# Feed-forward sums kept in PSUM banks and rescaled in place by quotients of group scales, in a transformer layer on eight cores

**Trace summary.** The page is one execution under the profiler, slowest core; times in us unless marked ns, Lnnn a source line. Parts: engine busy times, 40 slices in busy tenths (PEclk is TensorE's granted clock), DMA queues, the critical chain, the costliest instruction groups (busy, mean ns, idle before and its releaser), DMA issues.

```text
span 381.3 us, 8249 instructions; the slowest of 8 cores (375.9 to 381.3 us)
## 1 busy us (share of the span) xinstructions
PE 322.7 (85%) x2980; PEld 241.4 (63%) x2980; DVE 307.6 (81%) x739; ACT 238.9 (63%) x577; POOL 204.4 (54%) x189
## 2 busy tenths in 40 slices
PE   3957959999999899927989898989999898999780
PEld 1525837767766555415768677867777686778570
DVE  2688466768799650595799999999999999999975
ACT  4563422445586661123689888887978798898640
POOL 4006610553253231060248787878878787878763
PEclk9985988999999999975999999999999999999986
DMA  7997534045466549409800865684577458620003
GB/s 203 277 238 255 171 82 87 17 69 167 150 107 163 192 76 168 89 1 173 158 2 1 167 111 98 126 165 87 104 144 143 86 106 167 114 54 0 2 2 110
DMA packets 17543, 44.14 MB, mean 116 GB/s; under 512 B 2258, under 2 KB 10194, under 8 KB 15654
## 3 DMA queue, kind: packets, MB, share of 16 engines
q0 software_dynamic: 2016, 22.02, 30.9%
q1 hardware_dynamic: 15486, 21.59, 20.6%
HBM read 62.66 MB, written 2.97 MB: 172 GB/s over the span
## 4 chain that ended last, share of the span: by engine, by line
PE 40%; DVE 18%; DMA 16%; ACT 13%; issue 5%; SPq 4%; POOL 2%; POOLq 0%; DVEq 0%; ACTq 0%
PE bank L1139 12%; PE bank L1129 12%; ACT x_space L863 9%; DVE x_space L1444 8%; PE bank L909 6%; DMA q_turned<-rope_stage 4%; DMA x_space<-xT 3%; DMA k_turned<-rope_stage 3%; DMA w_in<-woT 2%; DMA q_stack<-q_turned 2%; DMA w_in<-w_second 2%; SPq L517 2%; PE bank L1006 2%; DVE rope_stage L1466 2%; DVE y L1366 2%
## 5 line engine op out<-in xcount | busy, mean ns | idle before, releaser
L1444 DVE SCALAR_TENSOR_TENSOR x_space<-bank,scales_in_sbuf,x_space 128x256 f32<-128x256 f32 x280 | 114.6, 470 | 5.0 <-PE bank L1129 4.5
L684 POOL TENSOR_TENSOR q_stack<-q_stack,x_space 128x512 f32<-128x512 f32 x81 | 104.0, 1298 | 6.0 <-ACT x_space L863 5.2
L863 ACT ACTIVATE x_space<-bank,scales_in_sbuf 128x256 f32<-128x256 f32 x218 | 86.4, 495 | 7.0 <-PE bank L1139 4.4
L684 POOL TENSOR_TENSOR k_stack<-x_space 128x512 f32<-128x512 f32 x28 | 35.5, 1269 | 47.6 <-ACT bank L863 30.2
L1129 PE MATMUL bank<-q_stack,wq_space 128*128 128x256 f16 x384 | 49.8, 273 | 0.0
L801 ACT ACTIVATE x_space<-bank 128x448 f32<-128x448 f32 (+1 forms) x48 | 24.8, 526 | 34.9 <-PE bank L992 19.2
L863 ACT ACTIVATE bank<-bank,ratios 128x256 f32<-128x256 f32 x112 | 45.1, 520 | 1.9 <-PE bank L1129 1.9
L1129 PEld LDWEIGHTS bank<-q_stack,wq_space 128*128 128x128 f16 x384 | 36.6, 98 | 5.4 <-DVE x_space L1444 0.2
L1466 DVE TENSOR_TENSOR rope_stage<-k_stack,rope_stage 128x256 f16<-128x256 f32 x28 | 35.3, 1259 | 1.0 <-ACT rope_stage L718 1.0
L1129 PE MATMUL bank<-q_stack,slot_space 128*128 128x256 f16 x256 | 34.5, 284 | 1.4 <-DVE q_stack L1409 1.4
L909 PE MATMUL bank<-x_space,wq_space 128*128 128x256 f16 x192 | 29.9, 288 | 5.5 <-DVE wq_space L1217 5.5
(11 more groups left out here) (116 smaller groups left out, 626.9 us busy)
## 6 DMA issues: line engine op xcount, KB each, us to landing
wq_space<-w POOLq DMA_DIRECT2D x6, 1536.0 KB, 12.5
slot_space<-w POOLq DMA_DIRECT2D x4, 1536.0 KB, 11.9
kv_space<-w POOLq DMA_DIRECT2D x4, 1536.0 KB, 12.2
w_in<-woT SPq DMA_DIRECT2D x8, 512.0 KB, 7.8
w_in<-w_late SPq DMA_DIRECT2D x8, 320.0 KB, 5.6
x_space<-xT SPq DMA_DIRECT2D x8, 256.0 KB, 6.1
w_in<-w_second SPq DMA_DIRECT2D x8, 256.0 KB, 6.8
w_in<-w_first SPq DMA_DIRECT2D x8, 192.0 KB, 6.1
```

Source lines behind the costliest of these rows:

```text
L684: nc.gpsimd.tensor_tensor(out, a, b, ALU.add).then_inc(pool_added, 1)
L863: return nc.scalar.activation(out, in_, ACT.Copy, scale=scale)
L1444: nc.vector.scalar_tensor_tensor(out=part, in0=source[:, half * T:(half + 1) * T], scalar=gate_scale(half, i, g), in1=part if n else first ...
```

**Old kernel.**

| what | value |
|---|---|
| time, median of 3 runs (lowest to highest) | 384.85 us (383.12 to 386.88) |
| span of the profiled execution, slowest core | 381.3 us |
| spans of the eight cores | 375.9 to 381.3 us |
| busy share of the span: PE, DVE, ACT, POOL | 85%, 81%, 63%, 54% |
| mean granted TensorE clock | 0.947 (die 0), 0.951 (die 1) |

**Task.**

```python
GROUP_SIZE = 128
H, I = 1024, 3584

def dequantize(imatrix, scales, zeros, group_size, out_dtype):
    rs = jnp.repeat(scales, group_size, axis=0)
    rz = jnp.repeat(zeros, group_size, axis=0)
    return ((imatrix.astype(rs.dtype) - rz.astype(rs.dtype)) * rs).astype(out_dtype)

def _L0_ffn_ref(x, gate_w, gate_z, gate_s, up_w, up_z, up_s, down_w, down_z, down_s):
    gate_proj = dequantize(gate_w, gate_s, gate_z, GROUP_SIZE, dt)
    up_proj = dequantize(up_w, up_s, up_z, GROUP_SIZE, dt)
    down_proj = dequantize(down_w, down_s, down_z, GROUP_SIZE, dt)
    gate = jax.nn.silu(jnp.dot(x, gate_proj))
    up = jnp.dot(x, up_proj)
    return jnp.dot(gate * up, down_proj)

x = _layernorm(x + attention(x, wq, wk, wv, wo))
x = _layernorm(x + _L0_ffn_ref(x, ...))
```

**Modification.** All eight groups of a tile now add up in one PSUM bank (a chain). After group g the bank is multiplied, in place, by the quotient of the scales of groups g and g + 1, and the next group's matmuls add on top; the last factor is the last scale, and the zero-point product is added to the same bank. Three banks take the tiles in turn. The four pairs of down outputs each have a bank of their own that lives through all 28 tiles, rescaled in place between tiles. Four of the eight rescalings of a tile are done by VectorE, each as one tensor_tensor over the whole bank, and four by ScalarE, each as two activations over half a bank; of the down banks VectorE takes three and ScalarE one. SiLU and the hidden product read the chain's bank. GpSimd splits the hidden values into halves and adds nothing. The orders of the three engines come from one table of places, in units of four matmuls, 13 to a tile. The quotients are made by VectorE before the last head group is normalised, ahead of the residual, where a smaller table of ratios was made after it. The memset of the accumulator goes.

```diff
-BANKS = 7
-LAG = 2
-BASE_GROUP = 0
-UNDER = {3: 4, 6: 7}
-ON_TOP = {top: g for g, top in UNDER.items()}
-FILL_ORDER = (0, 3, 1, 2, 6, 4, 5, "zero", 7)
-LATE_ZERO = 1
-H_BESIDE = 2
...
+CHAINS = (0, 1, 2)
+DOWN_BANKS = (3, 4, 5, 6)
+PAIRS_OUT = NT // 2
+PERIOD = 13
+LINK_AT = (0, 3.5, 8, 14, 18, 22.5, 27.5, 31)
+ZERO_AT = 35
+DOWN_AT = (41, 44.5, 51, 49)
+SUM_AT = 40.7
+GROUP_SUMS_AT = 7
+LINK_BY = ("act", "dve", "act", "act", "dve", "dve", "dve", "act")
+DOWN_BY = ("dve", "act", "dve", "dve")
+TAKEN_AFTER = 1.4
+DOWN_TAKEN_AFTER = 5.4
+SILU_AFTER, HIDDEN_AFTER, HALVES_AFTER = -0.3, 1.2, 3
...
+def fill_order():
+    events = [(GROUP_SUMS_AT, ("group_sums", 0, 0))]
+    for i in range(IT):
+        at = PERIOD * i
+        events += [(at + LINK_AT[g], ("link", i, g)) for g in range(GROUPS)]
+        events += [(at + ZERO_AT, ("zero", i, 0)), (at + SUM_AT, ("sum", i, 0))]
+        events += [(at + DOWN_AT[pair], ("down", i, pair)) for pair in range(PAIRS_OUT)]
+    return in_order(events)
+def engine_order(engine):
+    events = []
+    for i in range(IT):
+        at = PERIOD * i
+        events += [(at + LINK_AT[g] + TAKEN_AFTER, ("link", i, g)) for g in range(GROUPS) if LINK_BY[g] == engine]
+        if engine == "act":
+            events.append((at + ZERO_AT + SILU_AFTER, ("silu", i, 0)))
+        else:
+            events.append((at + ZERO_AT + HIDDEN_AFTER, ("hidden", i, 0)))
+        if i < IT - 1:
+            events += [(at + DOWN_AT[pair] + DOWN_TAKEN_AFTER, ("down", i, pair)) for pair in range(PAIRS_OUT) if DOWN_BY[pair] == engine]
+    if engine == "act":
+        events.append((GROUP_SUMS_AT + 4, ("group_sums", 0, 0)))
+    else:
+        events.append((GROUP_SUMS_AT + 5, ("group_sums", 0, 0)))
+    return in_order(events)
+FILLS = fill_order()
+FILLED = {fill: n + 1 for n, fill in enumerate(f for f in FILLS if f[0] in ("link", "zero", "down"))}
...
-        tmp = [both(x_space, n) for n in range(TMPS)]
-        resid_part = [view(x_space, n * 4 * T, 2 * T, F32) for n in range(2)]
-        final_part = [view(x_space, (TMPS + n) * 4 * T, 2 * T, F32) for n in range(2)]
-        first_part = [both(x_space, TMPS + n) for n in range(2)]
-        dve_part = [both(x_space, TMPS + 2 + n) for n in range(2)]
-        act_part = [both(x_space, TMPS + 4 + n) for n in range(2)]
-        gate_up = [both(k_stack, n) for n in range(2)]
-        silu = [both(k_stack, 2)[:, n, :] for n in range(2)]
-        hidden = [both(k_stack, 3)[:, n, :] for n in range(2)]
...
-            nc.gpsimd.memset(acc[:, :, :], 0.0).then_inc(acc_zeroed, 1)
-            pool.wait_ge(acc_zeroed, 1)
-            def add(out, a, b):
-                nc.gpsimd.tensor_tensor(out, a, b, ALU.add).then_inc(pool_added, 1)
-            def add_pair(i, pair):
-                pool.wait_ge(act_took, PLACE["down", i, pair][1] + 2)
-                wait(pool, pool_added, PAIR_ADDED[i, pair])
-                wait(pool, dve_took, PAIR_TOOK[i, pair])
-                add(acc[:, 2 * pair:2 * pair + 2, :], acc[:, 2 * pair:2 * pair + 2, :], tmp[TMP_AT[i, pair] % TMPS])
-            def join(i):
-                pool.wait_ge(act_took, PLACE["zero", i, 0][1] + 1)
-                pool.wait_ge(dve_took, PLACE["gate_up", i, DVE_GROUPS[-1]][1] + 2)
-                wait(pool, h_done, i - 1)
-                add(gate_up[i % 2], act_part[i % 2], dve_part[i % 2])
...
+            def halve_hidden(i):
+                pool.wait_ge(h_done, i + 1)
+                if i >= 2:
+                    pool.wait_ge(bank_full, max(filled("down", i - 2, pair) for pair in range(PAIRS_OUT)))
+                nc.gpsimd.tensor_copy(hs[0][i % 2], hidden[i % 2]).then_inc(h_hi, 1)
+                pool.wait_ge(h_hi, i + 1)
+                nc.gpsimd.tensor_tensor(hs[1][i % 2], hidden[i % 2], hs[0][i % 2], ALU.subtract).then_inc(h_lo, 1)
...
+            def scale_halves(b, by):
                 for half in range(2):
...
+                    part = bank[b][:, half * T:(half + 1) * T]
+                    last = nc.scalar.activation(part, part, ACT.Copy, scale=by[:, half:half + 1])
+                last.then_inc(act_took, 1)
+            def make_silu(i):
+                act.wait_ge(bank_full, filled("zero", i, 0))
+                wait(act, h_done, i - 1)
+                nc.scalar.activation(silu[i % 2], halves[chain(i)][:, 0, :], ACT.Silu, scale=1.0 / (X1_SCALE * S_SCALE)).then_inc(silu_done, 1)
...
+            for pair in (1, 2):
+                act.wait_ge(bank_full, filled("down", IT - 1, pair))
                 for half in range(2):
-                    copy_scaled(tmp[at % TMPS][:, half, :], bank[b][:, half * T:(half + 1) * T],
-                                down_scale(i, 2 * pair + half)).then_inc(act_took, 1)
...
+                    last = nc.scalar.activation(acc[:, 2 * pair + half, :], halves[DOWN_BANKS[pair]][:, half, :], ACT.Copy,
+                                                scale=down_scale(IT - 1, pair)[:, half:half + 1])
+                last.then_inc(acc_act, 1)
...
             def zero_points(i):
                 if i == 0:
                     pe.wait_ge(sums_set, 1)
                     pe.wait_ge(sz_copied, 96)
-                to = begin_bank("zero", i, 0)
+                taken(("link", i, GROUPS - 1), LINK_BY[GROUPS - 1])
                 for half in range(2):
-                    last = nc.tensor.matmul(to[:, half * T:(half + 1) * T], sz[0:GU_ROWS, half * INNER + i * P:half * INNER + (i + 1) * P],
-                                            sums[0:GU_ROWS, :], start=True, stop=True, skip_group_check=True)
+                    last = nc.tensor.matmul(halves[chain(i)][:, half, :], sz[0:GU_ROWS, half * INNER + i * P:half * INNER + (i + 1) * P],
+                                            sums[0:GU_ROWS, :], start=False, stop=True, skip_group_check=True)
                 last.then_inc(bank_full, 1)
-            def begin_bank(kind, i, which):
-                if EMPTIED[kind, i, which]:
-                    engine, taken = EMPTIED[kind, i, which]
-                    pe.wait_ge(dve_took if engine == "dve" else act_took, taken)
-                else:
+            def fill_group(i, g):
+                if g:
+                    taken(("link", i, g - 1), LINK_BY[g - 1])
+                elif i < len(CHAINS):
                     pe.wait_ge(resid_added, 2)
                     pe.wait_ge(resid_out, 2)
-                return bank[PLACE[kind, i, which][0]]
-            def fill_group(i, g):
-                if g in ON_TOP:
-                    to = bank[PLACE["gate_up", i, g][0]]
-                    pe.wait_ge(act_took, PLACE["gate_up", i, ON_TOP[g]][1] + 2)
                 else:
-                    to = begin_bank("gate_up", i, g)
+                    pe.wait_ge(h_done, i - len(CHAINS) + 1)
+                if g == 0 and i % 2 == 0:
+                    pe.wait_ge(slot_in[i // 2 % PAIRS], 16 * (i // 2 // PAIRS + 1))
                 for half in range(2):
                     for a in range(2):
-                        last = nc.tensor.matmul(to[:, half * T:(half + 1) * T], weights(i)[:, half * HID + g * P:half * HID + (g + 1) * P],
-                                                x1s[a][:, g, :], start=(g not in ON_TOP and half == 0 and a == 0), stop=(a == 1),
+                        last = nc.tensor.matmul(halves[chain(i)][:, half, :], weights(i)[:, half * HID + g * P:half * HID + (g + 1) * P],
+                                                x1s[a][:, g, :], start=(g == 0 and half == 0 and a == 0), stop=(a == 1),
                                                 skip_group_check=True)
                 last.then_inc(bank_full, 1)
             def fill_pair(i, pair):
-                to = begin_bank("down", i, pair)
+                if i:
+                    taken(("down", i - 1, pair), DOWN_BY[pair])
                 for half in range(2):
                     n = 2 * pair + half
                     for a in range(2):
-                        last = nc.tensor.matmul(to[:, half * T:(half + 1) * T], weights(i)[:, 2 * HID + n * P:2 * HID + (n + 1) * P],
-                                                hs[a][i % 2], start=(a == 0), stop=(a == 1), skip_group_check=True)
+                        last = nc.tensor.matmul(halves[DOWN_BANKS[pair]][:, half, :], weights(i)[:, 2 * HID + n * P:2 * HID + (n + 1) * P],
+                                                hs[a][i % 2], start=(i == 0 and half == 0 and a == 0), stop=(a == 1), skip_group_check=True)
                 last.then_inc(bank_full, 1)
...
+            for h, pairs in enumerate(((0, 1), (3, 2))):
                 for pair in pairs:
-                    if pair in down_pairs(IT - 1)[0]:
-                        pe.wait_ge(dve_took, PLACE["down", IT - 1, pair][1] + 2)
-                    else:
...
+            def scale_quotients():
+                dve.wait_ge(scales_in, 16)
+                for s in range(2):
+                    dve.wait_ge(rope_out[s], 16 * (len(ROPES) // 2))
```

(125 more changed lines are left out.)

161 lines of the change are left out of this document (37 added, 124 removed).

**Outcome.** Faster: a run takes 5.8% less time than it did.

The changed kernel took 362.5 us (median of four runs), the kernel before beside it 384.3 us (four runs). One run of the changed kernel fell in the chip's slower state (402.5 us) and is left out of the ratio; the median of the other three is 361.8 us. The ratio is 0.942, with a 95% interval of 0.936 to 0.947: 5.8% faster, some 22 us. The forecast was 371 us, with 362 to 384 as its range; 0.942 x 384.3 = 361.9 us lies just outside its lower edge, and the gain is 1.6 times the one forecast. The direction and the place of most of the gain were right, its size was not.

What follows compares the result with a forecast made beforehand. The prediction took the feed-forward block to be bound by the engines emptying the banks, not TensorE. From 384.85 us, - 18 (tiles) + 5.5 (filling and draining) - 1.5 (memset) gave about 371 us, range 362 to 384, 8 times in 10.

Steps and rivals of the forecast that it cites:

- VectorE is the bound before, TensorE can do a tile in 5.7 us: Feed-forward block before: VectorE busy all 40 us, a tile takes 6.5 us; TensorE's 52 matmuls unhindered would take 5.7 us.
- With seven full-bank products and one hidden product VectorE's load falls to 5.1 us, ScalarE's to 4.5 us, both under TensorE's 5.7: Feed-forward tile: VectorE's full banks at 0.64 us plus hidden product, ScalarE's ten half-bank rescalings at 0.40 us plus SiLU.
- 5.85 us per tile, since VectorE's queue will sometimes be late: Feed-forward tile: groups wait for rescalings in a close fit; 5.85 us per tile saves 28 x 0.65 = 18 us.
- allowance of 0.17 us per tile: Feed-forward tile: time added above TensorE's pace for rescalings that VectorE's queue delivers late, within the forecast 5.85 us.
- The worry: Feed-forward chains: each group waits for the rescaling before it, a round trip of about 0.44 + 0.8 us and handovers.
- The deeper pipeline costs 5 to 6 us more in filling and draining: Ends of the feed-forward block: a tile's last place is about 55, so filling and draining cost 15 us, not 9.
- The memset lies under a norm; 1.5 us on the path: Ahead of the feed-forward block: a norm of 3.4 us took 1.75 us without the memset; removing it saves 1.5 us.
- the larger table of quotients fits into VectorE's wait for the last attention values: Ahead of the feed-forward block: making the larger table on VectorE should fit into an existing wait; no time was charged.

**Why the forecast was right on the direction and wrong on the size.**

**The main cause.** GpSimd's additions are gone, and with them VectorE's waits beside them, so that the feed-forward block runs at TensorE's own pace. Before, a tile took 6.55 us and VectorE was busy in 80 of 80 us. With nothing changed but the size of GpSimd's three additions to the down sum per tile (1.29 us each before, 0.23 us with 4 of 256 tokens), the old kernel fell from 387.4 to 363.4 us and its block from 193.2 to 168.7 us, while all twelve bank passes of VectorE remained, at 0.47 us each. The two operations of VectorE with two SBUF operands gave back 1.18 us per tile: the low half of the hidden values went from 1.36 to 0.41 us, the product of gate and up from 0.64 to 0.41 us. That is more than the 6.55 - 5.68 = 0.87 us by which a tile had exceeded TensorE's time. In the trace of before each of these operations ends 0.28 to 0.30 us after an addition of GpSimd does, in every one of the 195 cases in 80 us of the eight cores: they were held until the addition was over. The changed kernel reaches the same 5.68 us per tile (52 matmuls of 0.109 us), and takes 362.5 us; it has neither the additions nor a VectorE operation of a tile with two SBUF operands. Moving the split of the hidden values to GpSimd alone, with its additions kept, did not do it: GpSimd was then busy 78.72 of 80 us and a tile took 6.4 us. One reserve stays: shrinking the additions also shortens GpSimd's own queue and its release of buffers, and no run parted this from the delay on VectorE; that VectorE was busy without a break before, and GpSimd 65 of 80 us, speaks for the latter.

The Trainium skill, "SBUF — State Buffer", section "Who interferes with whom", says that a VectorE instruction with two SBUF inputs contends with a GpSimd instruction that reads SBUF, while one with at most one SBUF input outside the two-port modes does not. The traces agree on both sides: 1.36 against 0.41 us for the first kind, 0.47 us with and without the additions for the passes that read a PSUM bank.

**"VectorE is the bound before, TensorE can do a tile in 5.7 us": right.** VectorE was busy in 40 of 40 us, though part of that was waiting beside GpSimd; TensorE now has none of 40 us idle, and the tile takes 5.68 us.

**"With seven full-bank products and one hidden product VectorE's load falls to 5.1 us, ScalarE's to 4.5 us, both under TensorE's 5.7": right, each a little too high.** VectorE is busy 67.7 of 80 us, 4.8 us per tile, and the hidden product takes 0.42 us, not 0.6; ScalarE is busy 57.9 of 80 us, 4.1 us per tile. But fewer and longer passes are not what made room: with each full-bank product cut back into two halves, the block took 173.3 us instead of 172.9. And the forecast did not see that the low half's 1.15 to 1.58 us was for the most part a wait beside GpSimd, which the end of the additions alone would have taken away.

**"5.85 us per tile, since VectorE's queue will sometimes be late": this is the step that failed most.** An allowance of 0.17 us per tile for late rescalings, 28 x 0.17 = 5 us, was charged with no row behind it. The measured tile is 5.68 us with no piece of another engine in its chain of waits, the same in all eight cores, with VectorE at 85% and ScalarE at 72%. The worry has a true core, but it showed as a fixed cost of every tile: with the split of the hidden values moved back to ScalarE and VectorE, in the order tried, the high half stood behind 1.53 us of rescalings, and the tile took 6.05 us in every core and the block 182.6 us.

**"The deeper pipeline costs 5 to 6 us more in filling and draining": right in kind, some 2 us too dear.** The changed block is 172.9 - 28 x 5.68 = 13.8 us above its steady pace (15 forecast). Before it was 193.2 - 28 x 6.55 = 9.8 us (9 forecast, though the forecast's own 191.9 - 28 x 6.5 is 9.9), and with the additions shrunk 168.7 - 159.0 = 9.7 us. So the chains cost 4 us here. The kernel before with shrunk additions, which computes only part of the sum, has the shorter block.

**"The memset lies under a norm; 1.5 us on the path": the mechanism was right, the term too small.** The stretch between the output projection and the feed-forward block fell by 3.93 us, from 13.58 to 9.65. In the old kernel with the memset put behind the norms and the ratios made earlier, it fell by the same 3.93 us: 2.60 us from the norm (3.41 to 0.81 us) and 1.33 us from the ratios. The forecast took the first norm's 1.75 us as the undisturbed price, but that norm runs beside a GpSimd addition as well; and it charged nothing for the ratios, although VectorE worked on them until 162.16 us, when the residual could have begun earlier. That the larger table of quotients fits into VectorE's wait for the last attention values was right: the output projection ends at 157.9 us in either kernel, and after the quotients VectorE is idle for 5.47 us before those values come. The same Trainium skill section lets a tensor_scalar enter a two-port mode that GpSimd's work blocks for a whole instruction, and makes the order of issue decide who waits; the traces agree on the blocking, as each held norm ends 0.55 us after GpSimd's addition or memset does (1.66 to 1.75 or 3.41 us instead of 0.81). On the order of issue they are not plain: the norm that took 3.41 us began 1.0 us before the memset and still waited for its end, while the norms that took 0.81 us had two issues of loads beside them that took 1.55 instead of 1.13 us. A memset behind five issues instead of two cost nothing.

In sum, the steps forecast were -18 + 5.5 - 1.5 = -14 us. Measured on the medians of the cores, the block gave -20.4 us (forecast -12.5), the norms -3.9 (forecast -1.5), the end -0.7 us (forecast 0). Of the 7.9 us missed in the block, 4.8 are the allowance of 0.17 us per tile, 1.4 the tile before (6.55, not 6.5 us), and the rest the filling and draining.

**What to carry to other kernels.**

Before an operation's duration is taken as its price, look for the same form with the neighbour engine idle: the 1.36 us of a VectorE subtraction was 0.41 us of work. Work given to GpSimd is not free beside a full VectorE: three additions of 1.29 us per tile cost the tile 0.87 us through VectorE. Where engines run in a fixed order and each has room, as here, the bounding engine's own time was the tile's time in every core; the doubt is better spent on whether a loop fits its places than on an allowance per tile.

**What the runs showed of the hardware that was not expected.**

- The same VectorE form, 128x256 f32 to f16 with both operands in SBUF, took 0.41 us with GpSimd's additions shrunk and 1.15 to 1.58 us beside them, each time ending 0.28 to 0.30 us after an addition ended; passes with a PSUM operand took 0.47 us either way.
- A VectorE tensor_scalar over 128x1024 f32 took 0.81 us undisturbed, 1.66 to 1.75 us beside one GpSimd addition and 3.41 us beside two load issues and a memset, though the memset's record begins 1.0 us after the norm's. With five issues in front of the memset the norm was not held at all. In either case a held norm ended 0.55 us after GpSimd's instruction did. What in the short sequence holds it from its first moment was not tried.
- In-place products on a bank cost VectorE 0.34 us per 256 columns in a row and 0.65 us per 512, so splitting a bank costs little.
